# Delta rule kernel: the loads of sums and keys wait for a couple's first outputs, and TensorE reads each tile's expert number once

## The chip, the cores and the metric

One core of one Trainium2 chip runs the whole program. The metric is device time in microseconds (us), the median of several executions: 4813.3 us for the kernel before (three executions, 4810.52 to 4817.75 us).

## The reference

Two layers over 4096 tokens of width 256. In the first, the normalized input goes through a gated delta rule and through a mixture of 16 experts, and both are added to it; the second layer (linear attention and a nested softmax attention) follows and is untouched by the change. The parts that matter here:

```python
def step(S, inp):                       # gated delta rule, 16 heads of 64x64, one token at a time
    q_t, k_t, v_t, g_t, b_t = inp
    Sk = jnp.einsum('bhkv,bhk->bhv', S, k_t)
    delta = jnp.einsum('bhv,bhk->bhkv', v_t, k_t) - jnp.einsum('bhv,bhk->bhkv', Sk, k_t)
    S = jnp.exp(g_t)[..., None, None] * S + b_t[..., None, None] * delta
    o_t = jnp.einsum('bhkv,bhk->bhv', S, q_t)
    return (S, o_t)

topk_scores, topk_idx = jax.lax.top_k(logits + router_bias, TOPK)      # experts, TOPK = 2 of 16
hidden = jax.nn.silu(gate_all) * up_all
out = jnp.einsum('nk,nkd->nd', combine, down_all)
```

## The kernel before

The program is a row of phases, each with a block of instruction streams, one for each engine, that meet through semaphores. Two phases are touched.

**phase_delta** computes the delta rule in chunks of 64 tokens, two chunks to a couple: 32 couples. In one call of `one(post, pre, ahead)` each engine does three things, interleaved by hand: the state-dependent half of couple `post`, the state-free half (the inverse of a triangular matrix by doublings) of couple `pre`, which is one ahead, and the preparation of couple `ahead`, two ahead. `couples` unrolls the first calls and the last three, and runs 28 of them as 14 trips of a loop with two couples to a trip, so each engine's stream has a backward branch every second couple; the instruction after `one`'s last is called the seam here. TensorE's order within a call is: `keys_keys` of `pre` (L825, `pd_pre<-k_t`), `residual(post, 0)` (L877/878), further products of `pre`, `updates`, then `outputs(post, 0)` (L889/890), `new_state`, `residual(post, 1)`, the doublings (L825, L864) with the second chunk's `updates`, `outputs` and `new_state` between them, and at the end the projection `project` (L903) in two halves.

SyncE (SP) issues the loads of couple `ahead` in four steps. `load_keys` is four DMAs of `sums` (L780, each one row of sums spread over 64 partitions) and one of `k_t` (L775). It waits until the earlier couple's keys, decays and differences are done; the last of these is VectorE's `diff` of `pre`, in the final part of the call before. Then comes `v_t`, after the second `residual` of `post` (`res_d`), then `q_t`, after the second `outputs` of `post` (`o_d`), and the rows of tokens for GpSimd's scatter. `sums` has one buffer, the three others two. Couple `ahead`'s `sums` are first read by ScalarE's `grown` (L967) near the end of the second `outputs`, and its keys by VectorE's `decays` and by TensorE in the next call.

**phase_experts** first computes the shared expert, then 79 tiles of 128 token slots. In step k TensorE transposes tile k (L1303), multiplies tile k-1 by its expert's gate and up weights (four products, L1312), transposes the hidden values of tile k-2 (L1319) and multiplies tile k-3 by its expert's down weights (L1326). The expert's number comes out of `g.owner` in SBUF by `value_load` into a register of TensorE's sequencer, once ahead of L1312 (L1306) and once ahead of L1326 (L1321); each is a TENSOR_LOAD, a FUSED_REGOPS and a SEQ_ASSERT. ScalarE copies the transposed tile (L1347), applies tanh (L1352) and copies the result (L1357); VectorE makes the hidden values (L1392, L1396) and copies their transpose (L1401).

Of the kernel before, what the change touches and what calls it, by code (L numbers as in the profile page):

```python
# [16 lines left out]
D = 256  # L17
# [13 lines left out]
NE, HID = 16, 128  # L31
# [76 lines left out]
def spread(ap, shape):  # L108

    return ap.to_broadcast(shape)  # L110
# [542 lines left out]
def phase_delta(nc, g, ctx):  # L653
# [10 lines left out]
    def sem(name):  # L664
        sems.append(ctx.enter_context(nc.semaphore("d_" + name)))
        return sems[-1]
# [46 lines left out]
    res_d, ress_d, w_d, u_d, udec_d, o_d, ocp_d = (sem(s) for s in ("res", "ress", "w", "u", "udec", "o", "ocp"))  # L713
# [37 lines left out]
    def fixed(eng, c):  # L751
        return Couple(eng, c, c % 2, c // 2 + 1) if 0 <= c <= LAST else None

    def couples(engine, one):


        for it in (-1, 0):
            one(fixed(engine, it), fixed(engine, it + 1), fixed(engine, it + 2))
        with looped(nc, engine, TRIPS) as i:
            mid = Couple(engine, i * 2 + 2, 0, i + 2)  # L760
            late = Couple(engine, i * 2 + 3, 1, i + 2)
            one(Couple(engine, i * 2 + 1, 1, i + 1), mid, late)
            one(mid, late, Couple(engine, i * 2 + 4, 0, i + 3))
        for it in range(2 * TRIPS + 1, LAST + 1):
            one(fixed(engine, it), fixed(engine, it + 1), fixed(engine, it + 2))
# [3 lines left out]
    @block.sync  # L769
    def _(sp):  # L770
        sp.dma_start(wo[:], g.given["wo_t"].rearrange("(n p) d -> p n d", p=P)).then_inc(wo_in, 16)

        def load(name, dst, n):
            src = g.couples_d[name][bass.ds(n.c, 1)].rearrange("a p n t -> p (a n) t")
            return sp.dma_start(dst[:, n.odd].rearrange("p n x t -> p n (x t)"), src)  # L775

        def load_keys(n):
            for x in range(2):
                for h in range(2):
                    sp.dma_start(sums[h * C:(h + 1) * C, x].rearrange("p n t -> p (n t)"),  # L780
                                 spread(g.sums_d[bass.ds(n.chunk[x], 1), h, :], [C, NPAIR * C])).then_inc(k_in[n.odd], 16)
            load("k", k_t, n).then_inc(k_in[n.odd], 16)

        def load_rows(n):
            if not n.first:
                sp.wait_ge(scattered[n.odd], n.emptied)
            sp.dma_start(rows[:, n.odd, :], g.xn_d[bass.ds(n.c * P, P), :]).then_inc(rows_in[n.odd], 16)

        load_keys(fixed(sp, 0))
        load("q", q_t, fixed(sp, 0)).then_inc(q_in[0], 16)  # L790
        load("v", v_t, fixed(sp, 0)).then_inc(v_in[0], 16)
        load_rows(fixed(sp, 0))

        def one(post, pre, ahead):
            if ahead is None:
                return
            if post is not None:
                for x in range(2):
                    sp.wait_ge(row_d[x], post.now)
                    sp.wait_ge(kg_d[x], post.now)  # L800
                    sp.wait_ge(grow_d[x], post.now)
            if pre is not None:
                for x in range(2):
                    sp.wait_ge(diff_d[x], pre.now)
                    sp.wait_ge(grow_d[x], pre.now)
            load_keys(ahead)
            if post is not None:
                sp.wait_ge(res_d, post.ended[1])
            load("v", v_t, ahead).then_inc(v_in[ahead.odd], 16)
            if post is not None:  # L810
                sp.wait_ge(o_d, post.ended[1])
            load("q", q_t, ahead).then_inc(q_in[ahead.odd], 16)
            load_rows(ahead)

        couples(sp, one)
        for r in range(2):
            sp.wait_ge(scattered[r], (LAST + 1) // 2 * 32)
# [375 lines left out]
def phase_experts(nc, g, ctx):  # L1193


    def sb(name, shape, dt=F32):
        return ctx.enter_context(nc.sbuf_tensor(name, shape, dt))
# [10 lines left out]
    gate_up = sb("gate_up", [P, KC, NE, 2 * HID])  # L1208
    down = sb("down", [HID, NE, D])
    x_tile = sb("e_x_tile", [P, RING, D])  # L1210
    x_t = sb("e_x_t", [P, 2, KC, P])
    act_h = sb("e_act_h", [P, 2, HID])
    hidden = sb("e_hidden", [P, 2, HID])
    hid_t = sb("e_hid_t", [P, 2, P])
# [5 lines left out]
    p_x, p_gu, p_h, p_y = banks[6:8], banks[0:2], banks[2:4], banks[4:6]  # L1220
# [9 lines left out]
    def staged(one):  # L1230

        for k in range(SLOT_TILES + 3):
            one(*(j if 0 <= j < SLOT_TILES else None for j in (k, k - 1, k - 2, k - 3)))
# [28 lines left out]
    @block.tensor  # L1262
    def _(pe):
        te = nc.tensor
        pe.wait_ge(g.experts_in, 16 * len(g.expert_loads))

        def shared_in(b):

            for u in range(2):
                n = 2 * b + u  # L1270
                if n >= 2:
                    pe.wait_ge(sglu_d, n - 1)
                for p_n, w in ((p_gate, g.sh_gate_sb), (p_up, g.sh_up_sb)):
                    for c in range(KC):
                        last = te.matmul(p_n[u][:], w[:, c, u * P:(u + 1) * P], g.xn_t[:, c, b * BLK:(b + 1) * BLK], start=c == 0, stop=c == KC - 1)
                last.then_inc(sgu_d, 1)

        def shared_out(b):
            pe.wait_ge(sglu_d, 2 * b + 2)
            for s in range(SUB):  # L1280
                if s % 2 == 0 and b > 0:
                    pe.wait_ge(sadd_d, (b - 1) * 2 + s // 2 + 1)
                for u in range(2):
                    last = te.matmul(p_out[s // 2][:, s % 2 * D:(s % 2 + 1) * D], sh_hid[:, b % 2, u, s * P:(s + 1) * P], g.sh_down_sb[:, u, :],
                                     start=u == 0, stop=u == 1)
                if s % 2 == 1:
                    last.then_inc(sout_d, 1)

        shared_in(0)
        for b in range(NB):  # L1290
            if b + 1 < NB:
                shared_in(b + 1)
            shared_out(b)

        pe.wait_ge(weights_in, 16 * (2 * KC + 1))

        def one(x, gu, h, dn):
            if x is not None:
                if x >= 2:
                    pe.wait_ge(xtc_d, x - 1)  # L1300
                pe.wait_ge(x_in[x % RING], (x // RING + 1) * 16)
                for c in range(KC):
                    last = te.transpose(p_x[x % 2][:, c * P:(c + 1) * P], x_tile[:, x % RING, c * P:(c + 1) * P], g.c("eye"))  # L1303
                last.then_inc(xt_d, 1)
            if gu is not None:
                e = pe.value_load(g.owner[0:1, gu:gu + 1], min_val=0, max_val=NE - 1)  # L1306
                pe.wait_ge(sglu_d, 2 * NB)
                if gu >= 2:
                    pe.wait_ge(glu_d, gu - 1)
                pe.wait_ge(xtc_d, gu + 1)  # L1310
                for c in range(KC):
                    last = te.matmul(p_gu[gu % 2][:, 0:2 * HID], x_t[:, gu % 2, c, :], gate_up[:, c, bass.ds(e, 1), :].rearrange("p a n -> p (a n)"),  # L1312
                                     start=c == 0, stop=c == KC - 1)
                last.then_inc(gu_d, 1)
            if h is not None:
                if h >= 2:
                    pe.wait_ge(htc_d, h - 1)
                pe.wait_ge(glu_d, h + 1)
                te.transpose(p_h[h % 2][:, 0:P], hidden[:, h % 2, :], g.c("eye")).then_inc(ht_d, 1)  # L1319
            if dn is not None:  # L1320
                e = pe.value_load(g.owner[0:1, dn:dn + 1], min_val=0, max_val=NE - 1)  # L1321
                pe.wait_ge(sadd_d, 2 * NB)
                if dn >= 2:
                    pe.wait_ge(y_d, dn - 1)
                pe.wait_ge(htc_d, dn + 1)
                te.matmul(p_y[dn % 2][:, 0:D], hid_t[:, dn % 2, :], down[:, bass.ds(e, 1), :].rearrange("p a n -> p (a n)"),  # L1326
                          start=True, stop=True).then_inc(dn_d, 1)

        staged(one)

    @block.scalar
# [1075 lines left out]
```

## Time and profile before

| | us |
|---|---|
| median of three executions | 4813.3 |
| the profiled execution | 4805.36 |
| its span, first to last instruction | 4803.6 |
| delta phase, first load to last projection | about 566 to 2255 |
| experts phase, routed tiles | about 2341 to 2518 |

The page lists the engines' busy time (PE is TensorE's matrix products, PEld its weight loads, SPq, PEldq and so on what a sequencer does without its engine), then DMA queues, groups of instructions and DMA issues. "Idle before, releaser" tells how long an engine stood still ahead of a group and what ended that; "issue" means that nothing the profile shows ended it, so that it was the sequencer's own time or its instructions' arrival. Queue q1 is the data of the DMAs, q8 and q14 are instructions. The instruction queue carries pages of 16 KB, which is 256 instructions of 64 bytes.

### The profile page before, as it was taken

The page shows a single profiled execution, that of the slowest core. Times are in us where ns is not written, and L with a number is a line of the kernel's source. Part 1 is how long each engine was busy: PE and PEld are TensorE (multiplying, and loading weights), DVE is VectorE, ACT ScalarE, POOL GpSimd, SP SyncE. Part 2 cuts the span into 40 slices and gives each one's busy share as a digit, 9 for nine tenths or more (in the row PEclk, how much of TensorE's full clock was granted, in tenths as well). Part 3 has the DMA queues.
Part 4 walks back from the last instruction along what each step waited for, and adds up shares of the span by engine and source line. Part 5 has one row for each costly group of instructions (what it writes and reads, how often), then busy time and mean ns, then how long its engine had stood idle before and what let it go on. Part 6 is the DMA issues. An engine that isn't in the chain of part 4 may idle for free. (4 is left out here: it accounts for less than half of the span.)

```text
span 4803.6 us, 155423 instructions
## 1 busy us (share of the span) xinstructions
PE 4474.6 (93%) x65039; PEld 2897.1 (60%) x65039; DVE 3306.0 (69%) x5496; ACT 1907.7 (40%) x2661; POOL 1037.1 (22%) x1042
## 2 busy tenths in 40 slices
PE   6899799999999999999986879999999999999998
PEld 6344399988998888887665633444444444444443
DVE  4799765555555555554337977878787878787877
ACT  1688511111111111111243425656565656565654
POOL 1000134333433433442007760000000000000000
PEclk9999899999999999999998969999999999999999
DMA  3444411111111111111233440000000000000000
GB/s 111 155 127 123 152 50 51 57 47 52 50 53 54 50 53 52 48 51 52 76 114 111 111 114 7 10 13 9 13 9 13 9 13 9 13 9 13 9 13 9
DMA packets 261644, 250.23 MB, mean 52 GB/s; under 512 B 51712, under 2 KB 230016, under 8 KB 260256
## 3 DMA queue, kind: packets, MB, share of 16 engines
q1 hardware_dynamic: 240528, 209.39, 14.6%
q0 software_dynamic: 6144, 16.79, 1.1%
q10 hardware_dynamic: 14352, 14.55, 0.9%
q8 instruction: 541, 8.86, 0.8%
q14 instruction: 79, 0.65, 0.0%
HBM read 135.27 MB, written 105.38 MB: 50 GB/s over the span
## 5 line engine op out<-in xcount | busy, mean ns | idle before, releaser
L2193 DVE TENSOR_REDUCE part_max<-p_m 128x1 f32<-128x512 f32 x2118 | 1363.3, 685 | 377.7 <-PE p_m L2035 370.2
L2175 ACT ACTIVATE prob<-p_s 128x1024 f32<-128x1024 f32 x1024 | 1047.7, 1023 | 748.6 <-PE p_s L2099 746.5
L2054 PE MATMUL p_o<-prob,v_one 128*64 128x512 f32 x4096 | 1054.3, 592 | 3.9 <-ACT prob L2175 0.5
L2035 PE MATMUL p_m<-keys,queries 96*64 96x512 f16 x4236 | 661.3, 387 | 27.3 <-DMA keys<-parts_d 19.7
L2099 PE MATMUL p_s<-queries,keys 97*64 97x512 f16 x4096 | 619.0, 380 | 0.0
L2099 PEld LDWEIGHTS p_s<-queries,keys 97*64 97x64 f16 x4096 | 228.0, 109 | 598.5 <-issue 593.4
L2035 PEld LDWEIGHTS p_m<-keys,queries 96*64 96x64 f16 x4236 | 238.6, 108 | 310.4 <-DVE part_max L2193 56.4
L825 PE MATMUL pd_pre<-inv,step 64*64 64x64 f32 x10240 | 375.5, 219 | 27.8 <-issue 25.7
L2003 POOL TENSOR_TENSOR attn<-o_num,o_inv 32x512 f32<-32x512 f32 x64 | 81.0, 1265 | 1459.2 <-DVE o_inv L2212 1452.8
L2054 PEld LDWEIGHTS p_o<-prob,v_one 128*64 128x64 f32 x4096 | 287.6, 136 | 162.7 <-issue 15.9
L825 PEld LDWEIGHTS pd_pre<-inv,step 64*64 64x64 f32 x10240 | 341.1, 135 | 56.3 <-issue 55.5
L559 PE MATMUL p_proj<-xn_t_all,proj_w_sb 128*128 128x512 f32 x768 | 337.1, 595 | 7.8 <-PEq L2338 7.8
L864 PE MATMUL pd_low<-step,inv 64*64 64x64 f32 x8192 | 298.2, 218 | 5.2 <-issue 4.8
L825 PE MATMUL pd_pre<-inv_low,upper 64*64 64x64 f32 x8192 | 295.3, 219 | 1.8 <-issue 0.9
L1064 DVE TENSOR_TENSOR step<-pd_pre,const 128x512 f32<-128x512 f32 x320 | 214.9, 687 | 101.5 <-PE pd_pre L825 99.7
L864 PEld LDWEIGHTS pd_low<-step,inv 64*64 64x64 f32 x8192 | 273.3, 135 | 8.8 <-issue 7.4
L825 PEld LDWEIGHTS pd_pre<-inv_low,upper 64*64 64x64 f32 x8192 | 271.6, 135 | 6.8 <-issue 4.3
L559 PEld LDWEIGHTS p_proj<-xn_t_all,proj_w_sb 128*128 128x128 f32 x768 | 146.6, 191 | 192.6 <-issue 187.4
L1068 DVE TENSOR_TENSOR inv_low<-low,pd_low 128x512 f32<-128x512 f32 x256 | 175.9, 687 | 122.4 <-PE pd_low L864 122.4
L1078 DVE TENSOR_TENSOR inv<-inv,pd_pre 128x512 f32<-128x512 f32 x256 | 176.0, 688 | 116.9 <-PE pd_pre L825 116.9
L976 ACT ACTIVATE rel<-diff 128x512 f32<-128x512 f32 x64 | 40.4, 632 | 501.8 <-DVE diff L1032 501.8
L991 ACT ACTIVATE o_t<-pd_a 128x512 f32<-128x512 f32 x64 | 38.2, 597 | 448.8 <-PE pd_a L890 448.8
(247 smaller groups left out, 6758.0 us busy)
## 6 DMA issues: line engine op xcount, KB each, us to landing
q_d<-conv_q SPq DMA_DIRECT2D x16, 1024.0 KB, 5.1
v_d<-conv_v SPq DMA_DIRECT2D x16, 1024.0 KB, 5.1
k_d<-conv_k SPq DMA_DIRECT2D x16, 1024.0 KB, 6.5
sums<-sums_d SPq DMA_DIRECT2D x128, 128.0 KB, 3.0
k_t<-k_d SPq DMA_DIRECT2D x32, 512.0 KB, 4.4
q_t<-q_d SPq DMA_DIRECT2D x32, 512.0 KB, 3.3
v_t<-v_d SPq DMA_DIRECT2D x32, 512.0 KB, 3.4
slots_d<-zero ACTq DMA_DIRECT2D x1, 10112.0 KB, 31.3
```

The source lines that it names most:

```text
L559: last = te.matmul(p_proj[u % RING][:], g.proj_w_sb[:, n, c, p * P:(p + 1) * P], g.xn_t[:, c, b * BLK:(b + 1) * BLK], start=c == 0, stop=c ...
L825: last = te.matmul(out[hs, p, :], lhs(p, hs), rhs(p, hs), start=True, stop=True)
L864: last = te.matmul(p_low[x][hs, p, :], inv[x][hs, p, :], step[x][hs, p, :], start=k == 1 and p == 0, stop=k == NL - 1, skip_group_check=True)
L1064: v.tensor_tensor(step[x][:], p_pre[x][:], over_pairs(masks[:, k - 1, :]), ALU.mult).then_inc(step_d[x], 1)
L1068: v.tensor_tensor(inv_low[x][:], low_1[x][:], p_low[x][:], ALU.add).then_inc(lowc_d[x], 1)
L1078: v.tensor_tensor(inv[x][:] if k < NL else inv_fin[:, n.ring[x]], inv[x][:], p_pre[x][:], ALU.add).then_inc(up_d[x], 1)
L2003: po.tensor_tensor(attn[at:at + DF, c, :], o_num[DEN[hh], :], o_inv[DEN[hh], :], ALU.mult).then_inc(attn_d, 1)
L2035: last = te.matmul(p_m[k % 2][x * HALF:(x + 1) * HALF, :], queries[0:ROW, p, hh, at:at + HALF], keys[0:ROW, 2 * p + hh, kb * BLK:(kb + 1) ...
L2054: product = te.matmul(p_o[64 * hh:64 * hh + VW, :], g.v_one[:, j, p, hh:hh + 2, :].rearrange("p a d -> p (a d)"), prob[:, j % 2, hh, :], s ...
L2099: last = te.matmul(p_s[j % 2][x * HALF:(x + 1) * HALF, hh, :], keys[0:KR, 2 * p + hh, at:at + HALF], queries[0:KR, p, hh, :], start=True, ...
L2175: a.activation(prob[:, j % 2], p_s[j % 2][:], ACT.Exp, scale=SCORE_SCALE).then_inc(exp_d, 1)
L2193: v.tensor_reduce(part_max[:, hh * SUB + sub, kb:kb + 1], p_m[k % 2][:], AX.X, ALU.max).then_inc(red_d, 1)
```

## The change

SP's stream of the delta phase gets one wait more: ahead of `load_keys(ahead)`, where there is a `post`, it waits until `o_d` has counted the first `outputs` of couple `post`. Nothing else moves in its order.

In the experts phase TensorE reads a tile's number once, in the step that transposes the tile, behind the four products of L1312 and ahead of the transpose of L1319, and keeps it in a register for the gate and up products a step later and for the down product three steps later.

```diff
+            if post is not None:
+                sp.wait_ge(o_d, post.ended[0])
             load_keys(ahead)
...
+        expert = {}
+
+        def find_expert(j):
+            expert[j] = pe.value_load(g.owner[0:1, j:j + 1], min_val=0, max_val=NE - 1)
+
         def one(x, gu, h, dn):
...
             if gu is not None:
-                e = pe.value_load(g.owner[0:1, gu:gu + 1], min_val=0, max_val=NE - 1)
                 pe.wait_ge(sglu_d, 2 * NB)
...
-                    last = te.matmul(p_gu[gu % 2][:, 0:2 * HID], x_t[:, gu % 2, c, :], gate_up[:, c, bass.ds(e, 1), :].rearrange("p a n -> p (a n)"),
+                    last = te.matmul(p_gu[gu % 2][:, 0:2 * HID], x_t[:, gu % 2, c, :], gate_up[:, c, bass.ds(expert[gu], 1), :].rearrange("p a n -> p (a n)"),
                                      start=c == 0, stop=c == KC - 1)
                 last.then_inc(gu_d, 1)
+            if x is not None:
+                find_expert(x)
             if h is not None:
...
             if dn is not None:
-                e = pe.value_load(g.owner[0:1, dn:dn + 1], min_val=0, max_val=NE - 1)
                 pe.wait_ge(sadd_d, 2 * NB)
...
-                te.matmul(p_y[dn % 2][:, 0:D], hid_t[:, dn % 2, :], down[:, bass.ds(e, 1), :].rearrange("p a n -> p (a n)"),
+                te.matmul(p_y[dn % 2][:, 0:D], hid_t[:, dn % 2, :], down[:, bass.ds(expert.pop(dn), 1), :].rearrange("p a n -> p (a n)"),
                           start=True, stop=True).then_inc(dn_d, 1)
```

## Rows read from the trace of the kernel before

**Rows 1.** The page, part 1: busy us, share of the span, instructions.
```profile
PE 4474.6 (93%) x65039; PEld 2897.1 (60%) x65039; DVE 3306.0 (69%) x5496; ACT 1907.7 (40%) x2661; POOL 1037.1 (22%) x1042
```

**Rows 2.** Groups by line, 13 loop trips (700 to 2112): busy, mean ns | idle before.
```profile
L825 PE MATMUL pd_pre<-inv,step 64*64 64x64 f32 x8628 | 316.9, 219 | 22.8 <-issue 22.4
...
L825 PE MATMUL pd_pre<-k_t 64*64 64x64 f32 x1728 | 71.4, 240 | 59.4 <-issue 59.4
```

**Rows 3.** Timeline of a seam with branch (start, us, engine, line, idle before); last, a later one.
```profile
1184.23 2.45 SPq L780 DMA_DIRECT2D sums<-sums_d  x4
1186.87 0.45 SPq L775 DMA_DIRECT2D k_t<-k_d  x1
1191.94 1.97 PE L825 MATMUL pd_pre<-k_t 64*64 64x64 f32 x32 [4.75 <-issue]
...
1818.55 0.69 PE L825 MATMUL pd_pre<-k_t 64*64 64x64 f32 x8 [4.05 <-issue]
```

**Rows 4.** Timeline of the seam before it, which has no branch.
```profile
1134.32 3.37 SPq L780 DMA_DIRECT2D sums<-sums_d  x4
1137.11 1.10 PE L825 MATMUL pd_pre<-k_t 64*64 64x64 f32 x32
```

**Rows 5.** TensorE's loop branches, ns min/median/max: delta (L759), attention (L1911).
```profile
L759 PEldq COMPARE_BRANCH  x14: 88/3862/4122, 766.8 to 2130.3; - x14
...
L1911 PEldq COMPARE_BRANCH  x7: 88/361/382, 3351.9 to 4776.2; - x7
```

**Rows 6.** DMA queues while that branch waits, 1186.56 to 1188.04, and then 1188 to 1192.
```profile
q1 hardware_dynamic: 175, 0.29, 77.0%
...
q8 instruction: 2, 0.03, 3.0%
```

**Rows 7.** Stretches about seams: us, busy by engine, PEclk, DMA share, GB/s.
```profile
770.58:774.00 3.42, 2.00 (x37) 2.03 (x39) 0.00 (x0) 0.00 (x0) 0.00 (x0) 0.50 0.04 13
2134.30:2137.60 3.30, 0.04 (x2) 0.03 (x2) 0.00 (x0) 0.15 (x1) 0.81 (x1) 1.00 0.04 10
```

**Rows 8.** Timeline within a couple, where the loads of q and rows go out.
```profile
1204.40 0.33 PE L890 MATMUL pd_a<-qk,u 64*64 64x64 f32 x4
...
1222.74 0.33 SPq L775 DMA_DIRECT2D q_t<-q_d  x1
1223.30 0.62 ACT L967 ACTIVATE grow<-sums 128x512 f32<-128x512 f32 x1
1227.64 0.56 PE L825 MATMUL pd_pre<-inv,step 64*64 64x64 f32 x12 [0.67 <-issue]
```

**Rows 9.** DMA queues in that couple, 1224.0 to 1225.2, and then 1225.2 to 1228.
```profile
q1 hardware_dynamic: 90, 0.37, 83.8%
...
q8 instruction: 1, 0.02, 2.1%
```

**Rows 10.** The page, part 6: KB each, median us from issue to landing.
```profile
k_t<-k_d SPq DMA_DIRECT2D x32, 512.0 KB, 4.4
```

**Rows 11.** Groups by line, routed tiles (2350 to 2500), weight loads: idle before, releasers.
```profile
L1312 PEld LDWEIGHTS e_bank<-gate_up,e_x_t 128*128 128x128 f32 x272 | 46.1, 189 | 28.3 <-issue 24.8
L1326 PEld LDWEIGHTS e_bank<-down,e_hid_t 128*128 128x128 f32 x136 | 20.2, 188 | 18.1 <-issue 18.1
```

**Rows 12.** Reading of one expert number at L1306: ns min/median/max.
```profile
L1306 PEldq TENSOR_LOAD <-owner x79: 293/300/514, 2339.2 to 2512.4; - x79
L1306 PEldq FUSED_REGOPS  x79: 151/151/172, 2339.8 to 2512.7; - x79
```

**Rows 13.** Timeline of one step of the routed tiles.
```profile
2388.14 0.73 PEld L1312 LDWEIGHTS e_bank<-gate_up,e_x_t 128*128 128x128 f32 x4 [0.36 <-issue]
2390.07 0.29 DVE L1396 TENSOR_TENSOR e_hidden<-e_act_h,e_bank 128x128 f32<-128x128 f32 x1
2390.30 0.73 PEld L1312 LDWEIGHTS e_bank<-gate_up,e_x_t 128*128 128x128 f32 x4 [0.36 <-issue]
2391.05 0.14 PEld L1319 LDWEIGHTS e_bank<-const,e_hidden 128*128 128x128 f32 x1
```

## The prediction

> **What bounds the kernel now.** I read the page first: TensorE is busy for 93% of the span [rows 1], so time is won where TensorE stands still, and only there. Then the groups by line of the delta phase, for the idle time ahead of TensorE's products: in the 13 full loop trips it stands still 59.4 us ahead of the first product of a couple, and 22.4 us ahead of one doubling product [rows 2]. Both are "issue": no engine and no data held it, its instructions weren't there. The timeline then gives the place. At the seam with the loop's branch TensorE is idle for 4.75 us while `sums` and `k_t` are being loaded (the shortest such gap is 4.05) [rows 3]; at the seam without a branch the same loads go out and there is no gap [rows 4]. So 59.4 / 13 = 4.57 us a trip. Source rows of the branch name it: it takes 3.86 us at the median here and 0.36 us in the attention loop [rows 5]. The queues show why: in its first 1.5 us 0.29 MB of data move at 77% of the DMA engines and no page of instructions, in the next four two pages do [rows 6]. The second group is the same thing inside a couple: `q_t` is issued at 1222.74 and TensorE runs dry at 1226.97 for 0.67 us [rows 8], a page having begun only behind 0.37 MB of q at 84% [rows 9]; 22.4 us over 26 couples is 0.86 us each [rows 2].
>
> In the routed tiles a step lasts 2.16 us (2390.30 - 2388.14), and TensorE's weight loads stand still twice in it for "issue": ahead of L1312 and of L1326 [rows 13], in 68 steps 24.8 and 18.1 us [rows 11], so 0.365 and 0.266 us a step. Ahead of each stands a read of the expert number: 0.30 us of load and 0.15 us of register work [rows 12].
>
> **The change, part by part.** *The branch's gap.* The burst of loads leaves it. What stays is a page that must be fetched. Its quiet price is bounded from below by the one gap of that kind without data traffic: at the loop's exit TensorE does nothing for 3.3 us at 10 GB/s [rows 7]; and from above by the shortest gap with traffic, 4.05 us [rows 3]. From 4.57 us that gives 0.5 to 1.3 us a trip; I take 0.82, nearly the middle (3.75 us left): 13 x 0.82 = 10.7 us, range 7 to 17. A gain of all of it is a rival, below.
>
> [...]
>
> *The clock.* [...] Behind the 3.3 us of the loop's exit it stays at the higher level [rows 7]. A gap of 3.75 us lies between 3.3, which didn't cost the clock, and 4.05, which did; I take no gain, and up to 1.3 us x 13 = 17 us in the rival.
>
> *The same burst, moved.* SP has nothing else to do when the wait ends, so it issues at once: `sums` will go out at about 1204.7 (1204.40 + 0.33) instead of 1184.23 in the branch's couple [rows 3, 8], and `k_t` 2.6 us later. ScalarE first reads these sums at 1223.30 [rows 8]; `k_t`, issued at about 1207.3 with 4.4 us to landing [rows 10], is there at 1211.7, 11 us early: no data wait. Behind SP's new wait are queued the v, q and row loads. v waits for a later TensorE product than the new one, and the five issues take 3.1 us, so v is not moved by more than a fraction of a us, and it isn't needed before the next couple. ACT, DVE, POOL and TensorE get no new wait. But TensorE fetches a page about every 4 us (64 instructions in 1.1 us [rows 4], 256 in a page), and the burst lasts some 6 us, so one or two fetches fall into it in each of 30 couples. Each costs between nothing (the seam without a branch [rows 4], where however long projection products precede) and 0.86 us (the q burst [rows 2]). The first four loads are small and spaced out by 0.65 us each; only `k_t` resembles q. I take 0.25 us a couple: 30 x 0.25 = 7.5 us, range 0 to 26.
>
> [...]
>
> *The read numbers.* One read of two goes, and the other is issued behind the four products of L1312, 0.73 us of weight loads, which cover its 0.45 us and more. So the gap ahead of L1312 (0.365) should go whole: 79 x 0.365 = 28.8 us. The gap ahead of L1326 (0.266) should mostly go, since the remaining read no longer stands between L1319 and L1326. It now stands ahead of L1319, though, whose issue waits for it. Floor of a step: 2.16 - 0.23 - 0.36 = 1.57 us, a gain of 0.63 x 79 = 50 us. What is late next: VectorE's hidden value is done at 2390.36 (2390.07 + 0.29) for the transpose at 2391.05 [rows 13], 0.69 us of slack of which 0.63 would be used up. Too close to claim all. I take 0.46 us a step, the first gap and a third of the second: 79 x 0.46 = 36.3 us, range 28 to 48. The 237 instructions removed (79 x 3) also shift all later TensorE code against the page limits, by 19 places modulo 256. If the attention loop's six taken branches came to miss a page as the delta loop's do, that would cost 6 x 4.6 = 28 us; I give it nothing, since 19 places of 256 are few.
>
> *Sum.* 36.3 + 10.7 - 7.5 = 39.5 us off. The profiled execution took 4805.4 us, so 4765.9; the median of the runs stands 7.9 us above it, at 4813.3, and so the forecast is 4774.
>
> **The rivals.** *A: the step is held by another chain* (VectorE's hidden value and its copy, or ScalarE in order). For it: the 0.69 us of slack. Against it: that slack covers the 0.46 us I claim. Then a step saves 0.19 us, 15 us in all: 4813.3 - 15 - 3 = 4795 us.
>
> *B: the burst is the whole of the branch's gap.* Then the branch takes 0.36 us as in attention [rows 5] and the clock stays at its higher level: 13 x (3.5 + 1.3) = 62 us instead of 10.7. For it: the same hint stands in both loops, and the only visible difference is the traffic. Against it: the page begins behind the branch, and the quiet exit still lost 3.3 us [rows 7]. 4813.3 - 36.3 - 62 + 7.5 = 4722 us.
>
> *C: the moved burst starves TensorE in each couple, and the kernel is slower.* Place: the products behind the first `new_state`, in 30 couples. Price: two fetches at 1.2 us, above the q burst's mean of 0.86 since k and v follow one another: 30 x 2.4 = 72 us, so 4813.3 - 36.3 - 10.7 + 72 = 4838 us. It decides from (36.3 + 10.7 + 9.6) / 30 = 1.9 us a couple. Its milder form, one or two fetches at 0.86, is 26 to 52 us: 4792 to 4818 us.
>
> *D: the wait does nothing*, because it is over when SP reaches it. The old waits end with `diff` at the seam and `outputs` ends some 12 us later [rows 3, 8], so this is out.
>
> **How the numbers follow.** Forecast 0.65, with its own range of 4762 to 4788; A 0.12 (4795); B 0.08 (4722); C mild 0.11, C full 0.04. The likeliest gives 4774 us. The bounds of the terms reach from 4813 - 48 - 17 = 4748 to 4813 - 28 - 7 + 26 = 4804 us; for 8 in 10 I leave out B and C full, and take 4756 to 4802. Faster by over 0.2% (below 4804, about what a measurement of this kernel can tell from no change): forecast, B, nearly all of A and half of mild C, 0.87. Same: the rest of mild C and a little of A, 0.09. Slower: C full, 0.04.
>
> **What would show it.** In the profile after, the first `sums` load of a couple stands behind its first `outputs`. The branch takes 3.0 us instead of 3.86, and the "issue" ahead of `pd_pre<-k_t` falls from 59.4 to about 49 us in the same 13 trips. New "issue" gaps of 0.2 to 0.9 us stand in the products some 12 to 20 us into a couple, 7 us in all; the 22.4 us at the q loads stay. PEclk still falls behind the branch. A step of the routed tiles lasts 1.70 us, with no issue gap ahead of L1312 and under 0.2 us ahead of L1326. The prediction is wrong if the branch stays at 3.86 us, if the middle gaps add up to more than 26 us, or if a step stays above 1.8 us.

## The result, and the profile after

The changed kernel takes 4788.97 us at the median of 5 runs (4777.82 to 4796.74), against 4810.55 for the kernel before (median of 5 runs): a ratio of 0.9949, 95% interval 0.9936 to 0.9961, or 21.6 us less. The forecast was 39.5 us less. The profiled execution is the slowest of the five, 4796.74 us with a span of 4795.0, and the one of the kernel before (4805.36) is faster than all five of its timed runs, so the ledger of the two traces shows 8.6 us less, not 21.6. TensorE is as busy as in [rows 1]:

```profile
PE 4458.9 (93%) x65039; PEld 2901.3 (61%) x65039; DVE 3306.1 (69%) x5496; ACT 1907.8 (40%) x2661; POOL 1037.1 (22%) x1042
```

I split the span at events that both traces have (first and last product of the delta phase, first and last `e_y`):

| stretch | before, us | after, us | difference |
|---|---|---|---|
| delta phase, first product on `k_t` to last projection | 1681.8 | 1707.8 | +26.0 |
| from there to the first `e_y` | 90.7 | 91.8 | +1.1 |
| routed tiles, first to last `e_y` | 170.5 | 130.1 | -40.4 |
| from the last `e_y` to the end | 2285.5 | 2290.5 | +5.0 |

The experts gave 4 us more than forecast. The delta phase, which should have come out 3 us shorter, is 26 us longer; and 5 us appeared behind the last stage that the change touches. The windows of the delta phase, before and then after (us, busy us of PE, PEld, DVE, ACT and POOL, PEclk, DMA share, GB/s), say how the 26 us are made up: 108 us without a product before, 124 after, and another 10 us in which the product rows themselves are longer, at the same granted clock. One trace overstates the loss, though. The kernel `experts_only` below has the delta phase of before, and it took 1689.8 us there; `after_att100` has the changed one, and it took 1692.0. So a single trace of this phase can be off by 8 to 16 us, and how much the change costs here is better read from the medians below.

```profile
575.00:2257.00 1682.00, 1573.84 (x48128) 1497.50 (x48128) 941.93 (x1408) 200.48 (x352) 650.25 (x608) 0.98 0.16 50
```

```profile
575.00:2283.00 1708.00, 1584.06 (x48128) 1501.89 (x48127) 941.92 (x1408) 200.62 (x352) 650.13 (x608) 0.98 0.16 50
```

**The groups by line** in the same 13 trips as [rows 2] (columns as there):

```profile
L827 PE MATMUL pd_pre<-inv,step 64*64 64x64 f32 x8695 | 320.1, 219 | 36.5 <-issue 36.5
L866 PE MATMUL pd_low<-step,inv 64*64 64x64 f32 x6976 | 256.1, 219 | 8.2 <-issue 7.8
L827 PE MATMUL pd_pre<-inv_low,upper 64*64 64x64 f32 x6925 | 253.0, 219 | 4.3 <-issue 2.9
...
L827 PE MATMUL pd_pre<-k_t 64*64 64x64 f32 x1728 | 68.6, 234 | 51.6 <-issue 51.6
```

Ahead of a couple's first product 59.4 us became 51.6. Ahead of the inverse's doubling product 22.8 became 36.5. That is the trade in two rows: 7.8 us won at the seam, 13.7 lost inside the couple, before the two other products of the inverse are counted. Sorted by place in the same 13 trips, the gaps ahead of the inverse's three products that stand within 8 us behind a `q_t` load sum to 22.5 us before and 25.5 after. Those up to 13 us behind a couple's first `sums` load are new: none before, 20.2 us after. So the new idle time stands behind the moved burst.

**The seam** with the branch and the moved loads behind it, in the timeline (the one of before is [rows 3]):

```profile
1203.49 1.79 PE L827 MATMUL pd_pre<-k_t 64*64 64x64 f32 x32 [4.19 <-issue]
...
1215.80 3.36 SPq L780 DMA_DIRECT2D sums<-sums_d  x4
1219.34 0.45 SPq L775 DMA_DIRECT2D k_t<-k_d  x1
```

The branch's row (ns, minimum, median, maximum) has 3.22 us at the median in place of 3.86 [rows 5]:

```profile
L759 PEldq COMPARE_BRANCH  x14: 88/3220/3432, 770.0 to 2155.5; - x14
```

And the windows around it show that the branch now waits in silence (6 GB/s), and that the clock is lost all the same: PEclk 0.54 in the 3.4 us behind the gap, nearly all of it at 0.50, where it was 0.50 before [rows 7].

```profile
1198.00:1203.40 5.40, 1.30 (x36) 1.01 (x32) 0.69 (x1) 0.38 (x1) 1.70 (x2) 1.00 0.03 6
1203.50:1206.90 3.40, 3.40 (x68) 3.40 (x70) 1.29 (x2) 0.00 (x0) 0.71 (x1) 0.54 0.00 0
```

**Inside a couple** the new gaps look like this one; the timeline of another couple:

```profile
1053.83 3.10 SPq L780 DMA_DIRECT2D sums<-sums_d  x4
1057.11 0.44 SPq L775 DMA_DIRECT2D k_t<-k_d  x1
...
1058.53 0.34 SPq L775 DMA_DIRECT2D v_t<-v_d  x1
...
1062.82 1.03 PE L827 MATMUL pd_pre<-inv,step 64*64 64x64 f32 x29 [1.47 <-issue]
```

and the DMA queues in three stretches of it, 1050.5 to 1055.1, 1055.1 to 1060.2 and 1060.2 to 1061.3 us (packets, MB, share of the 16 engines):

```profile
q8 instruction: 1, 0.02, 1.3%
...
q1 hardware_dynamic: 424, 0.95, 57.6%
...
q1 hardware_dynamic: 121, 0.43, 98.6%
q8 instruction: 1, 0.02, 5.0%
```

Pages of TensorE's code begin at 1046.60, 1050.45 and 1054.95 us, 3.9 and 4.5 us apart; the next begins at 1060.32, 5.4 us later. In the whole stretch between them not one page moves, while 0.95 MB of sums, k and v do. The page takes 0.88 us, and 1.6 us behind it TensorE goes on: 1.47 us lost. Note `v_t`: it goes out 4.7 us behind the first `sums` load, where before it came 18 to 24 us behind it. The moved burst is thus sums, k and v in one piece, 1.5 MB over some 8 us.

**The routed tiles.** The weight loads of the two lines that use an expert's number, groups by line (2370 to 2500 us; [rows 11] of before), and the reading of the number ([rows 12]), which is three instructions:

```profile
L1318 PEld LDWEIGHTS e_bank<-gate_up,e_x_t 128*128 128x128 f32 x312 | 53.2, 190 | 6.3 <-issue 2.1
L1333 PEld LDWEIGHTS e_bank<-down,e_hid_t 128*128 128x128 f32 x151 | 22.6, 188 | 7.6 <-issue 1.5
```

```profile
L1302 PEldq TENSOR_LOAD <-owner x79: 296/302/553, 2366.5 to 2499.0; - x79
L1302 PEldq FUSED_REGOPS  x79: 151/151/172, 2367.1 to 2499.3; - x79
L1302 PEldq SEQ_ASSERT  x79: 18/18/23, 2367.3 to 2499.6; - x79
```

Before, a second reading of the same three stood at L1321, besides the one at L1306; 79 x 3 = 237 is what the changed kernel has fewer:

```profile
L1321 PEldq TENSOR_LOAD <-owner x79: 296/300/388, 2346.1 to 2516.5; - x79
L1321 PEldq FUSED_REGOPS  x79: 151/151/151, 2346.4 to 2516.8; - x79
L1321 PEldq SEQ_ASSERT  x79: 18/18/18, 2346.6 to 2517.1; - x79
```

One step in the timeline ([rows 13] of before):

```profile
2400.77 0.73 PEld L1318 LDWEIGHTS e_bank<-gate_up,e_x_t 128*128 128x128 f32 x4
...
2401.08 0.29 DVE L1403 TENSOR_TENSOR e_hidden<-e_act_h,e_bank 128x128 f32<-128x128 f32 x1
2401.53 0.14 PEld L1327 LDWEIGHTS e_bank<-const,e_hidden 128*128 128x128 f32 x1
...
2402.42 0.73 PEld L1318 LDWEIGHTS e_bank<-gate_up,e_x_t 128*128 128x128 f32 x4
```

A step is 1.65 us here and 1.668 on average from the first `e_y` to the last, against 2.186 before: 0.52 us a step. Both issue gaps are gone but for 2.1 and 1.5 us in all. VectorE's hidden value is done at 2401.37, 0.16 us ahead of its transpose: of the 0.69 us of slack, 0.53 are used.

**The tail.** The last products, before and then after:

```profile
4786.57 2.04 PE L2067 MATMUL p_f<-lin_o,lin 128*128 128x256 f32 x4 [7.13 <-issue]
4788.41 1.91 PE L2069 MATMUL p_f<-nest_ob,attn 128*128 128x256 f32 x4
```

```profile
4772.65 2.05 PE L2074 MATMUL p_f<-lin_o,lin 128*128 128x256 f32 x4 [7.13 <-issue]
...
4776.26 1.87 PE L2076 MATMUL p_f<-nest_ob,attn 128*128 128x256 f32 x4 [1.57 <-issue]
```

There is a new gap of 1.57 us for "issue", and in the last windows of each kernel (4790 to 4803 before, 4776 to 4795 after) the granted clock is 0.82 and 0.59: it came back later. It is 0.50 for 13.7 us before and for 23.9 after, so the last products ran longer at it.

```profile
4790.00:4803.00 13.00, 8.09 (x25) 5.40 (x24) 1.70 (x4) 0.00 (x0) 0.00 (x0) 0.82 0.12 42
```

```profile
4776.00:4795.00 19.00, 13.21 (x28) 8.52 (x27) 1.70 (x4) 0.00 (x0) 0.00 (x0) 0.59 0.08 28
```

### The profile page after: what moved, and what is told of

It is laid out like the page before. It is cut to its first block and busy times, and to the rows that moved or that the text cites. A ratio compares the mean times of both kernels' runs of the same rounds, so it can differ in the third digit from the quotient of the medians.

```text
span 4795.0 us, 155158 instructions
## 1 busy us (share of the span) xinstructions
PE 4458.9 (93%) x65039; PEld 2901.3 (61%) x65039; DVE 3306.1 (69%) x5496; ACT 1907.8 (40%) x2661; POOL 1037.1 (22%) x1042
## 5 line engine op out<-in xcount | busy, mean ns | idle before, releaser
L978 ACT ACTIVATE rel<-diff 128x512 f32<-128x512 f32 x64 | 40.4, 631 | 508.7 <-DVE diff L1034 508.7
```

## The experiments

Twelve kernels in three groups of four, each group on one chip with the kernel before beside it: 4811.7, 4808.9 and 4794.2 us. The kernel before differs by 0.4% between them, so kernels of two groups are compared by their ratios only.

### Each half alone

`experts_only` is the change without its two lines on SP:

```
-            if post is not None:
-                sp.wait_ge(o_d, post.ended[0])
             load_keys(ahead)
```

> The routed experts' half of the change alone; the delta phase's loads stay at the seam. If the two halves simply add, as the profile after suggests (routed tiles 40 us shorter, delta phase 26 us longer, last products 5 us longer), this takes 4811 - 40 + 5 = 4775 us, with a step of 1.67 us and a delta phase of 1682 us as before. If instead TensorE's shifted instructions or the shorter experts phase were what made the delta phase longer, this is as slow as the changed kernel, about 4789 us.

4776.57 us, ratio 0.9927 (0.9911 to 0.9944). The step is 1.667 us, so the 40 us are there; the time behind the last `e_y` is 2290.6 us as in the changed kernel, so the tail's 5 us belong to this half; that its 237 fewer TensorE instructions do it by moving the code behind them against the page limits is tried with `after_att100`. 40 - 5 = 35 us is what is left in the median.

`wait_only` is the kernel before with only those two lines.

> SP's new wait alone; the experts are as before. Theory: the moved burst costs TensorE more pages in the middle of a couple than it gives back at the branch, so this is slower than before by 10 to 26 us (4821 to 4837 us), with a branch of about 3.2 us and new gaps in the doubling products. My prediction's term was a gain of 3 us (4808 us). If the delta phase's 26 us in the profile after were chance of one execution, this lies within 4 us of before.

4820.98 us, ratio 1.0017 (1.0008 to 1.0027), a loss of about 8 us and no gain. The branch is at 3.17 us, so the seam was relieved as meant, and the loss is inside the couples. The idle time ahead of the inverse's three products (575 to 2190 us) is 55.3 us; the same sum in the kernel before is 34.4, and 39.5 in `experts_only` with the same delta phase, so sums that are 5 us apart are not told apart.

```profile
L827 PE MATMUL pd_pre<-inv,step 64*64 64x64 f32 x9744 | 358.7, 219 | 41.1 <-issue 39.2 <-DVE step L1066 1.4
L866 PE MATMUL pd_low<-step,inv 64*64 64x64 f32 x7840 | 286.3, 219 | 8.6 <-issue 8.2
L827 PE MATMUL pd_pre<-inv_low,upper 64*64 64x64 f32 x7808 | 285.0, 219 | 5.6 <-issue 4.7
```

### Is it the wait or the traffic, and which traffic?

`wait_small_both` keeps the wait, the place and the number of transfers, and cuts what they carry; the couples from the third on work on stale sums and keys.

```
-                    sp.dma_start(sums[h * C:(h + 1) * C, x]..., [C, NPAIR * C]))
+                    sp.dma_start(sums[h * C:h * C + few, x]..., [few, NPAIR * C]))   (few = 2)
-            load("k", k_t, n)
+            sp.dma_start(k_t[0:16, n.odd]..., g.couples_d["k"]...[0:16])
```

> The wait as above, but from the second couple on each load of sums brings 2 of 64 partitions and the load of keys 16 of 128, so the burst is nearly gone while waits, order and instructions stay (couples from the third on work on stale sums and keys). Theory of the pages: the new gaps behind the first outputs vanish, the branch stays near 3.0 us and the gap at the q loads stays; 13 x 0.8 us faster than before, and 25 to 30 us faster than the same wait with full loads, about 4798 us. Rival, that the wait itself or SP's later order costs the time: as slow as the wait with full loads.

4794.26 us, ratio 0.9961 (0.9946 to 0.9975), 26.7 us under `wait_only` on the same chip, and the idle time of the three products is back at 34.7 us:

```profile
L830 PE MATMUL pd_pre<-inv,step 64*64 64x64 f32 x9983 | 364.7, 219 | 29.9 <-issue 28.6 <-DVE step L1069 1.3
L869 PE MATMUL pd_low<-step,inv 64*64 64x64 f32 x8000 | 288.7, 218 | 3.5 <-issue 3.0
L830 PE MATMUL pd_pre<-inv_low,upper 64*64 64x64 f32 x7937 | 288.3, 219 | 1.3 <-issue 0.6
```

The wait itself costs nothing that can be seen; the bytes do. v's load, which now follows behind k's, was never cut, and what it adds wasn't tried.

`wait_small_sums` cuts the sums alone, `wait_small_keys` k alone (the same edits, one at a time).

> The moved loads alone, with the four transfers of sums cut to 2 of 64 rows from the third couple on (those couples then work on stale sums); k's 512 KB a couple stay whole, and the experts are as before. Leaving out both transfers gave back 26.7 us. The two are 512 KB each. Theory: what hurts is the traffic by its bytes, so half comes back: 4808, with gaps ahead of the inverse's products between those of the two earlier runs (42.3 and 29.9 us ahead of inv, step). Rival: the sums, which are issued first and lie closest to the page's fetch, do it all: 4796. Rival: k alone does it: 4820.

> The moved loads alone, with k's transfer cut to 16 of its 128 rows from the third couple on (those couples then work on stale keys); the four transfers of sums stay whole. Cutting the sums alone took the time from 4821 to 4796, and cutting k as well took no more (4794). Theory one: it is the sums' traffic, whatever goes with it, that holds back the fetch of TensorE's next page of code: 4818 to 4823 with some 56 us of gaps ahead of inv, step; low; inv_low, upper. Theory two: it is the total of what is under way, and below some amount it costs nothing; then cutting either is enough: 4796 with some 36 us of gaps.

4795.86 us, ratio 0.9978 (0.9968 to 0.9989), and 4788.57 us, ratio 0.9989 (0.9979 to 0.9998). Neither transfer is the culprit alone. Two measures disagree on how much each gives back. By the visible gaps of one trace each, either cut is enough: the idle time of the three products is 37.0 and 33.0 us, as with both. By the ratios it isn't: of the 0.56% between `wait_only` (1.0017) and both cuts (0.9961), the sums alone give back 0.39% and k alone 0.28%, that is 19 and 13 us of 27. The guess that half the bytes cost half of the time was right for k, whose ratio lies between what the two theories expected, and too low for the sums.

`wait_k_first` leaves nothing out and only turns the order round:

```
         def load_keys(n):
+            load("k", k_t, n).then_inc(k_in[n.odd], 16)
             for x in range(2):
 ...
-            load("k", k_t, n).then_inc(k_in[n.odd], 16)
```

> The moved loads alone, whole, but k's transfer issued ahead of the four of sums in place of behind them; nothing is left out. If what hurts is that the sums' transfers (the first 3 us of the burst) meet the request for the next page, which falls due 4 to 5 us behind the first issue, then k's 512 KB there instead may hurt less or more, and the gaps ahead of the inverse's products should change place by about the length of k's issue (0.4 us): 4806 to 4816. If it is the presence of 256 small packets at any place ahead of v's load: 4821 as with the sums first.

4793.47 us, ratio 1.0000 (0.9990 to 1.0009): 8 us better than `wait_only` by the ratios, inside the first theory's 4806 to 4816 once that is scaled to this faster chip; the theory itself had left open which way the time would go. The gaps of the inverse fell to 34.3 us, as low as before (34.4) and with both cuts (34.7):

```profile
L827 PE MATMUL pd_pre<-inv,step 64*64 64x64 f32 x9931 | 363.6, 219 | 28.1 <-issue 26.4 <-DVE step L1066 1.4
L866 PE MATMUL pd_low<-step,inv 64*64 64x64 f32 x7968 | 288.7, 218 | 4.4 <-issue 3.9
L827 PE MATMUL pd_pre<-inv_low,upper 64*64 64x64 f32 x7936 | 286.3, 219 | 1.8 <-issue 1.4
```

These traces suggest that what counts is how much is still under way when a page falls due. In `wait_only` a page begins 0.1 to 1.1 us behind the first `sums` issue and the next 4 to 5 us later. There k's 512 KB go out 3.4 us behind that first issue and v's follow, and both lie right on the second page, whose start comes 4.1 to 6.6 us behind the first issue; k lands 4.9 us behind its issue (median), at about 8.3 us. With k first, the page behind the burst starts 3.5 to 4.9 us behind the first of the sums, close to its rhythm elsewhere (one in 3.9 us at the median of the loop before), and k has landed by then (3.0 us); with the sums cut, SP issues k 1.7 us behind the first issue and not 3.3, and its data are through by about 4.5 us (the page starts at 4.3 to 5.3 us). This is read from the starts of pages and issues in these traces; it wasn't tried by a shift of k in small steps. And it isn't all: between `wait_k_first` and `wait_small_both` there are still 0.4%, and between the single cuts and both 0.2 to 0.3%, at the same visible gaps, which stay open.

### Where a loop's head lies in a page of code

The branch of 3.2 us without traffic called for another cause. `slot100_before` is the kernel before, with TensorE's loop head of the delta loop placed 100 instructions into a page of 256 (the other engines' as they were). The page of before has 541 packets on TensorE's queue of instructions, 16.4 KB each, and TensorE 136206 instructions in all, its sequencer's among them, so 252 to a packet:

```profile
q8 instruction: 541, 8.86, 0.8%
```

The edit:

```
-        with looped(nc, engine, TRIPS) as i:
+        pe_head = {engine.engine: 100} if engine.engine == nc.tensor.engine else None
+        with nc.Fori(0, TRIPS, engines=[engine.engine], hint_back_edge=True, head_slot=pe_head) as i:
```

> The kernel before with one change: the head of TensorE's delta loop is laid at place 100 of an instruction page, so that the page with the branch is entered earlier. All loads stay at the seam. Theory: the branch waits because the page it jumps to is asked for only when the last page is entered, a few instructions ahead of the branch; with some 100 instructions more of lead the branch falls from 3.8 us to under 1.5 us, the gap at the seam below 3.3 us, the clock stays at its higher level, and 13 trips give 35 to 60 us (4751 to 4776 us). Rival, the burst of loads makes the whole wait: the place within the page changes nothing, 4811 us.

4804.11 us, ratio 0.9981 (0.9971 to 0.9991): above the 4751 to 4776 expected. The source rows of its branches tell why (the delta loop's is L760 here, the attention loop's L1912; the loop has one more taken branch, at its entry):

```profile
L760 PEldq COMPARE_BRANCH  x15: 80/741/1621, 668.5 to 2106.5; - x15
...
L1912 PEldq COMPARE_BRANCH  x7: 88/3699/3958, 3329.5 to 4782.0; - x7
```

The delta loop's branch fell from 3.86 to 0.74 us at the median, with the loads still at the seam. The starts of the pages in the traces show why. In the kernel before the last page ahead of a branch begins 4.8 to 5.4 us ahead of it, and the next one only 0.6 to 1.7 us (median 1.4) into the branch. With the loads moved away (`wait_only`) it begins 0.5 us into it (median): that is what the traffic had cost. With the head at 100 a page begins 1.1 to 2.0 us ahead of the branch and none falls into it. So most of the branch's wait is a page that is begun too late, and the loads put less than 1 us on top. The theory's cause, that the page is asked for only as the last one is entered, isn't shown: the traces have the start of a page and not what asks for it.

But the placing moved all code behind it, and the attention loop's head came to lie badly: 3.70 us in place of 0.36 [rows 5], with the clock lost again (0.50 for 3.4 to 6.8 us) behind four of the six; the time behind the last `e_y` grew from 2285.5 to 2315.0 us.

`seam_heads` therefore places the attention loop's head at 100 too, and adds the experts' half, with the loads at the seam. `heads_only` has the two heads without the experts' half.

> The experts' half of the change, with the loads of sums and k left at the seam as before, and the heads of two of TensorE's loops (the delta loop and the attention loop) placed 100 instructions into a 256-instruction page of code. My theory: each of the three gains stands in its own stage and they add. Experts alone took 35 us from the median; the placed head of the delta loop took 25 us from that loop (a branch of 0.9 us in place of 3.8, one fall of the clock in place of 13), and lost 29.5 us behind the routed tiles only because it moved the attention loop's head to a bad place (its six branches 3.5 to 4.0 us there in place of 0.37). With that head placed too, those six branches should be back near 0.37 us and the time behind the last expert tile near 2286 us, so 4811 - 35 - 25 = 4751 (4742 to 4760). Rival: a placed head only moves the wait to another page border inside each loop, 4770 or more. Rival: the shifts of the second norm's code or the tail cost another 5 to 10 us, 4758.

> The kernel before with the two loop heads of TensorE placed (delta loop and attention loop, both 100 instructions into a page), and nothing of the change. With the experts' half, the three together took 87 us from the median; experts alone took 35. Theory: the gains lie in different stages and add, so the heads alone take 87 - 35 - 5 (the tail that the experts' half lost and the placed attention head gave back) = 47: 4762. Rival: as with the delta loop's head alone, whose delta loop was 1657 us long and not 1635 us: 25 us, 4785.

4721.74 us, ratio 0.9821 (0.9805 to 0.9838), 87 us less than before and the fastest kernel of all, where 60 were expected; and 4743.29 us, ratio 0.9895 (0.9878 to 0.9911), 51 us less, the 47 expected. 0.9895 x 0.9927 = 0.9823: the heads and the experts add up, so what was expected too low was the heads' part. It had been taken from `slot100_before`, whose delta phase (1657.0 us) I had set against the first trace of before (1681.8); in its own group `experts_only`, which leaves this phase alone, took 1689.8. That explains 8 of the 26 us by which the heads' part was too low; the rest stays open (below). In `seam_heads` the delta phase is 1634.9 us long, the clock falls in it twice in place of 13 times (to 0.50, for 3.4 us each, where it was 3.4 to 6.8), and its attention branches are at 0.35 us:

```profile
L760 PEldq COMPARE_BRANCH  x15: 88/687/1460, 666.6 to 2083.0; - x15
...
L1918 PEldq COMPARE_BRANCH  x8: 88/352/376, 3023.8 to 4685.5; - x8
...
L826 PE MATMUL pd_pre<-k_t 64*64 64x64 f32 x2026 | 73.1, 221 | 22.4 <-issue 21.4 <-DVE inv_fin L1079 1.0
```

The seam isn't free even so: 21.4 us of "issue" are left ahead of the first product, some 1.6 us a trip.

`burst_heads` is `seam_heads` with the two lines on SP, that is, the whole change with placed heads.

> The whole change (loads a fifth into the couple, experts' numbers ahead), with the same two loop heads placed. Theory one: the moved burst costs what it cost before, 16 to 27 us, by delaying pages of code that TensorE needs inside the couple, wherever the loop's head lies: 4768 to 4778, with gaps ahead of the inverse's products (inv, step; low; inv_low, upper) of some 50 us as in the changed kernel. Rival: the burst costs only at certain distances between a page border and the burst; with the head moved by a part of a page the borders fall elsewhere and the gaps shrink to the 27 to 35 us of the kernel before: 4751, as the kernel with the loads at the seam.

4734.50 us, ratio 0.9845 (0.9828 to 0.9861): 12.8 us above `seam_heads` on the same chip. Here the branch has nothing to win ("issue" ahead of the first product is 20.7 and 21.4 us), so this is the price of the moved traffic by itself, below the 16 to 27 expected. The two traces, 15.7 us apart, have 8.9 us of it in the delta phase and the rest behind it, 3.3 of them behind the last `e_y`, where neither kernel was expected to differ; so the delta phase's part may be less than 12.8. The three products lose 44.1 us, against 24.8 in `seam_heads` (and 16.0 in `heads_only`, with the same delta phase):

```profile
L828 PE MATMUL pd_pre<-inv,step 64*64 64x64 f32 x10176 | 375.7, 219 | 24.1 <-issue 22.4 <-DVE step L1067 1.3
L867 PE MATMUL pd_low<-step,inv 64*64 64x64 f32 x8192 | 306.5, 218 | 18.6 <-issue 18.1
L828 PE MATMUL pd_pre<-inv_low,upper 64*64 64x64 f32 x8160 | 297.2, 219 | 1.4 <-issue 0.6
```

`heads_208` is `seam_heads` with the delta loop's head at 208 in place of 100.

> The experts' half with loads at the seam and the attention loop's head at 100 as in the fastest kernel so far (4721.7), but the delta loop's head 208 instructions into a 256-instruction page in place of 100. It leaves 48 instructions (some 0.7 us of TensorE's work) behind the branch before the next page is needed, in place of 156 (2.3 us). Theory: how much of the head's page is left decides what of the fetch of some 3 us is seen; so the branch with the gap behind it costs about 1.6 us a trip more than with 156 left, and the clock falls behind some of the 13: 4721.7 + 21 + 5 to 10 = 4750 (4742 to 4760). Rival: the place in the page doesn't count once a head is placed: 4722.

4744.52 us, ratio 0.9899 (0.9883 to 0.9916), 0.8% or 37 us above `seam_heads`, where 28 were expected; that the place doesn't count is out. Here a page begins 2.7 to 2.9 us ahead of the branch. The row of the branch is short, and misleads: the wait has gone to the first products behind it, 49.7 us (7.4 of them at the first couple for data) and 14.0 us, and the clock falls to 0.50 ten times.

```profile
L760 PEldq COMPARE_BRANCH  x15: 87/352/467, 668.2 to 2110.7; - x15
...
L826 PE MATMUL pd_pre<-k_t 64*64 64x64 f32 x2048 | 83.8, 229 | 49.7 <-issue 41.3 <-DMA k_t<-k_d 7.4 <-DVE inv_fin L1079 1.0
...
L826 PE MATMUL pd_low<-q_t,k_t 64*64 64x64 f32 x2048 | 78.3, 219 | 14.0 <-issue 14.0
```

`after_att100` is the changed kernel with only the attention loop's head placed, for the tail.

> The changed kernel with one thing more: the head of TensorE's attention loop placed 100 instructions into a page, near where it lay in the kernel before. Theory: the 5 us that the changed kernel loses behind its last attention trip (32.7 us against 27.4) come from a page border that slid into the last block's products by the 237 removed TensorE instructions (a gap of 1.57 us, and the granted clock low for 10 us longer). With the place restored the tail should be 27.4 us again: 4784, ratio 0.9938 to 0.9945 in place of 0.9949. Rival: the tail's 5 us have another cause (the clock's own rhythm), and nothing moves: 4789.

4773.66 us, ratio 0.9929 (0.9912 to 0.9945). Behind the last `e_y` it takes 2285.1 us, 5.4 less than the changed kernel, and the gap of 1.57 us ahead of the last block's products is gone:

```profile
4754.82 2.04 PE L2075 MATMUL p_f<-lin_o,lin 128*128 128x256 f32 x4 [7.13 <-issue]
4756.66 1.91 PE L2077 MATMUL p_f<-nest_ob,attn 128*128 128x256 f32 x4
```

The tail's theory holds. The ratio fell by 0.2% where 0.04 to 0.11% was expected; the two intervals overlap, and the rest isn't explained.

What stays open on this side: with the same head at 100 the delta phase took 1657.0 us in `slot100_before` and 1615.3 in `heads_only`. The two differ only in the attention loop's head, far behind this phase. They ran in different groups, those of 4811.7 and 4794.2 us, and the two traces of before's delta phase (1681.8 and 1689.8) show what one execution can be off by; nothing here shows what the rest is.

## Why the prediction was right, and where it was not

The direction, the range for eight in ten (4756 to 4802) and the stage that pays were right. The size was not: 21.6 us in place of 39.5, a time 1 us above the forecast's own range of 4762 to 4788. Part of what is left of the gain is luck, since an error of about 4 us in the experts offset some of the larger one in the loads.

- *The read numbers*, 36.3 us forecast: 40.4 in the trace. The gap ahead of L1312 went whole as said, and of that ahead of L1326 nearly all went, where a third was claimed: 0.52 us a step in place of 0.46. The slack of 0.69 us that made me cautious was used to 0.53 and held. The floor was worked out with a slip: 2.16 less the two gaps is 1.53 us and not 1.57, and 1.57 would be a gain of 0.59 and not 0.63. The term didn't rest on it. A is out.
- *The branch's gap*, 10.7 us forecast: 7.8 (59.4 to 51.6). The branch is at 3.22 us, not 3.0. The choice between the bounds was a little high, its sign and mechanism right: with the traffic gone the page begins 0.5 us into the branch in place of 1.4.
- *The clock*, no gain forecast: it still falls, to 0.54 in the 3.4 us behind a gap of 4.19 us. It was 0.50 for 3.4 us before [rows 7]. No run shows the 1.3 us a trip that rival B put on it: behind the gap of before the first 32 products took 1.97 us and without a gap 1.10 [rows 3, 4], so 0.87 us more; here they took 1.79.
- *The same burst, moved*, 7.5 us forecast, and this is the step that failed. In the trace the idle time ahead of the inverse and of v's product grew by 24.7 us, and the product rows by 10, 1.2 us for each of 30 couples in place of 0.25; in the medians it is 13 us with placed heads and 27 between `wait_only` and `wait_small_both`. The sign of being wrong, middle gaps above 26 us, wasn't reached (20.2 us in 13 trips, single gaps up to 1.74 us and not 0.9). The prediction had the right rows but one: it had v's load rightly as hardly moved, but counted a burst of some 6 us, sums and k, and left out that v's data now follow at once, 4.7 us behind the first issue. And it took the seam without a branch [rows 4] as the lower bound and then leaned to it, because the four `sums` loads "are small and spaced out" and only k resembles q. The spacing seems to do harm and not good: it carries k 3.3 us on, to the moment when the next page falls due, and `wait_k_first`, which takes it away, won 8 us back. The row nearest to that was the q burst's 0.86 us [rows 2, 9], and 30 x 0.86 = 26 us stood in the text as the upper bound only.
- *What lies behind the change*: the shift by 237 instructions was priced for attention's branches alone and given nothing. Those did stay at 0.36 us, but the last block got a gap of 1.57 us and a longer stretch at the lower clock: 5 us.

With the terms as measured in the medians, experts 40, tail 5 and the loads' two halves 8 to 11 the wrong way, 4810.6 - 40 + 5 + 8 to 11 comes to 4784 to 4787 us. The 11 is not independent: it is the changed kernel against `experts_only`.

**The rivals.** C's mechanism was right and its price too high: the moved burst starves TensorE within the couples, at 13 to 27 us, where its mild form had 26 to 52 and its full form 72; the time lies under its 4792. B was wrong in its cause, for the burst is not the whole of the gap. A branch of 0.5 to 0.7 us and a clock that mostly stays are to be had, by placing the loop's head. That 4722 us was measured then, B's very number, is luck: it is another kernel, with the loads at the seam and two heads placed. D is out by the seam's timeline.

**What the traces say of the branch and of pages beside traffic.** The delta loop's branch waits 3.2 us in silence, with a page that begins 0.5 us into it, and 0.5 to 0.7 us with the head at 100, with the loads at the seam or not; the attention loop's waits 0.35 us. Both loops have the same hint, so what it did depended on the place of the head: 3.86 or 0.69 us in the delta loop, 0.36 or 3.70 in the attention loop. And pages do feel other traffic: 0.95 MB moved without a page between two that begin 5.4 us apart, where one in 3.9 us is the median of the loop before, and cutting the sums and k out of such traffic gave 26.7 us back. Whether the page waits at the DMA engines or is asked for late, no trace shows.

## What to carry to other kernels

Where a well-filled TensorE stands still for "issue", look at the starts of its pages of code: first at the place of the loop's head in its page, which was worth 51 us here against 22 for the change studied, and only then at the traffic beside it. A burst of loads is not free because nobody waits for its data (this one cost 13 to 27 us): price it by the worst row of the trace in which such a burst meets running products, and try the order of its transfers, which was worth 8 us. And an edit that removes instructions moves all code behind it (237 fewer cost 5 us in a last block that the change doesn't touch); read the branches and the last block of the stages that it didn't touch.

## What was not expected of the hardware

- The place of a loop's head in its page of code decides between 0.35 and 3.9 us for the same branch with the same hint (delta loop 3.86 and 0.69, attention loop 0.36 and 3.70). In the delta loop's trace a page begins 0.6 to 2.1 us ahead of the branch with the head at 100; before, the last one ahead begins some 5 us ahead of it and the next only within it.
- A short row of the branch doesn't mean that it is cheap: at 208 it is 0.35 us, and the two groups of products behind it lose 34 us more than with the head at 100 (49.7 - 7.4 + 14.0 against 22.4).
- With the sums or k cut (512 of 1024 KB, v's load whole), or with all of it in another order, the visible gaps are gone, yet by the ratios only 30 to 70% of the time comes back.
- Chips differ by 0.4% on this kernel (4794.2 and 4811.7 us), and single traces of the same delta phase by 8 to 16 us, more than several of the effects measured.
